# Float32 third tiles, ScalarE masked diagonals and a new early order in a CIN tower on one core

## The edit

- In blocks 0 to 4 the third tile of each half is multiplied in plain float32, from `products` and the unsplit weights `w0_ab_sb`, by one matmul instruction of the program; ScalarE and VectorE no longer split that tile there, and `multiply` also waits for the layer of the block before.
- In blocks 0 to 4 `diag` is made by four ScalarE activations, each with one column of the mask as its scale, in place of one VectorE multiplication.
- The looked up parts of block 0 are copied from PSUM into `parts` by three ScalarE copies; its three DMAs go.
- The order at the start is new: `hot_ids` and `hot_bounds` are loaded through ScalarE's queue; the row numbers of the later blocks and the first one-hot columns of chunk 1 stand behind the split of block 0; in `early_step` the split of block 1 stands ahead of the one-hot columns; the split of the dense operands moves from the start of step 1 to the end of step 6.

```diff
--- before.py
+++ after.py
@@ -67,10 +67,18 @@
 
 MADE = {0: [(1, 4), (1, 5), (1, 6)], 1: [(2, 0), (2, 1), (2, 2), (2, 3), (2, 4)],
         2: [(2, 5), (2, 6), (3, 0), (3, 1), (3, 2)], 3: [(3, 3), (3, 4), (3, 5), (3, 6)]}
+
+DENSE_STEP = CHUNK_BLOCKS + 2
 LOOKED_UP = {0: MADE[0], 2: MADE[1], 3: MADE[2][:2], 4: MADE[2][2:] + MADE[3]}
 TAKEN_OUT = {0: 1, 3: 2, 4: 3}
 IN_HEAD = [(1, 0), (1, 1), (1, 2), (1, 3)]
 RING = 10
+
+
+EXACT_BLOCKS = CHUNK_BLOCKS + 1
+
+
+SPREAD_BY_ACT = CHUNK_BLOCKS + 1
 
 
 def dlrm_cin_tower(nc, hot_tiles, table, id_first, id_rest, hot_table, hot_ids, hot_bounds, hot_iota,
@@ -177,6 +185,7 @@
         one_hot_ready = sem("one_hot_ready")
         one_hot_used = sem("one_hot_used")
         hot_ready = sem("hot_ready")
+        first_placed = sem("first_placed")
         select_loaded = sem("select_loaded")
         ident_loaded = sem("ident_loaded")
         w0_loaded = sem("w0_loaded")
@@ -260,8 +269,6 @@
         @block.sync
         def _(sp):
             sp.dma_start(id_first_sb[:], id_first).then_inc(ids_loaded, DMAS_IN)
-            sp.dma_start(hot_ids_sb[:], hot_ids).then_inc(hot_ids_loaded, DMAS_IN)
-            sp.dma_start(hot_bounds_sb[:], hot_bounds).then_inc(hot_ids_loaded, DMAS_IN)
             sp.dma_start(select_sb[:], select).then_inc(select_loaded, DMAS_IN)
             sp.wait_ge(hot_ids_step, 3)
             sp.dma_start(rows_dram.rearrange("u (c b) -> (u c) b", c=ID_ROWS), hot_rows[:]) \
@@ -291,7 +298,7 @@
                         .then_inc(hot_placed[k % CHUNK_BLOCKS], DMAS_IN)
 
             sp.wait_ge(zeroed, 1 + 2 * CHUNK_BLOCKS)
-            for n in range(CHUNK_BLOCKS):
+            for n in range(1, CHUNK_BLOCKS):
                 place_hot(n, n)
             sp.dma_start(wtop1_sb[:], wtop1).then_inc(top_loaded, DMAS_IN)
             sp.dma_start(b1_sb[:], b1).then_inc(top_loaded, DMAS_IN)
@@ -373,8 +380,6 @@
             dve.wait_ge(hot_split, 1)
             nc.vector.tensor_tensor(hot_left[:], hot_table_sb[:], hot_parts[:, :, 0, :], ALU.subtract) \
                 .then_inc(hot_left_ready, 1)
-            dve.wait_ge(rest_ids_loaded, DMAS_IN)
-            number_rows(id_rest_sb, rows_sb[:, CHUNK_BLOCKS:BLOCKS], 4)
             dve.wait_ge(w0_loaded, 2 * DMAS_IN)
             nc.vector.tensor_tensor(w0_ab_sb[:], w0_ab_sb[:], w0_ba_sb[:], ALU.add) \
                 .then_inc(w0_step, 1)
@@ -410,7 +415,11 @@
             def stack_parts(n, k, first):
 
                 dve.wait_ge(third_part, n + 1)
-                dve.wait_ge(hot_placed[k % CHUNK_BLOCKS], HOT_DMAS * (n // CHUNK_BLOCKS + 1))
+                if n:
+                    dve.wait_ge(hot_placed[k % CHUNK_BLOCKS],
+                                HOT_DMAS * (n // CHUNK_BLOCKS + (k % CHUNK_BLOCKS > 0)))
+                else:
+                    dve.wait_ge(first_placed, PARTS)
                 if not first:
                     dve.wait_ge(outer_done, 2 * (n - 1))
 
@@ -427,6 +436,8 @@
                     dve.wait_ge(outer_done, 2 * n + 2)
                 if not first:
                     dve.wait_ge(lo_ready, 4 * (n - 1) + 2 * h + 2)
+                    if n - 1 < EXACT_BLOCKS:
+                        dve.wait_ge(layer_done, 2 * (n - 1) + h + 1)
                 others = kept[k % 2]
                 second = outer_ps[:, 1 + h:2 + h, :]
                 nc.vector.tensor_tensor(products[h][:, PIECES[0], :], second.broadcast_to([P, 2, COLS]),
@@ -436,13 +447,14 @@
 
             def take_lo(n, h, first):
 
-                for i, tiles in enumerate(PIECES):
+                exact = n < EXACT_BLOCKS
+                for i, tiles in enumerate(PIECES[:1] if exact else PIECES):
                     dve.wait_ge(hi_ready, 4 * n + 2 * h + i + 1)
                     if not first:
                         dve.wait_ge(layer_done, 2 * (n - 1) + h + 1)
                     nc.vector.tensor_tensor(products_lo[h][:, tiles, :], products[h][:, tiles, :],
                                             products_hi[h][:, tiles, :].bitcast(F32),
-                                            ALU.subtract).then_inc(lo_ready, 1)
+                                            ALU.subtract).then_inc(lo_ready, 2 if exact else 1)
 
             def split_squares(n):
 
@@ -460,6 +472,13 @@
                 mine = masks_sb[:, 0:PER_TILE, None].broadcast_to([P, PER_TILE, GROUPS * SLOTS])
                 nc.vector.tensor_tensor(diag[k % 2][:], rows, mine, ALU.mult).then_inc(diag_ready, 1)
 
+            def split_dense():
+                for i, (all_, parts_, low) in enumerate(((wtop1_dense_sb, wtop1_dense_hl, slice(64, 96)),
+                                                         (dense_sb, dense_hl, slice(32, 64)))):
+                    dve.wait_ge(dense_rounded, i + 1)
+                    nc.vector.tensor_tensor(parts_[low], all_[low], parts_[low].bitcast(F32),
+                                            ALU.subtract).then_inc(dense_split, 1)
+
             def split(n, k, first):
                 take_rest(n, k, first)
                 take_third(n, k)
@@ -468,15 +487,16 @@
             def early_step(n):
 
                 take_lo(n, 1, n == 0)
+                take_rest(n + 1, n + 1, False)
                 split_squares(n)
+                take_third(n + 1, n + 1)
+                stack_parts(n + 1, n + 1, True)
                 for c, u in MADE[n]:
                     one_hot_columns(c, u)
-                take_rest(n + 1, n + 1, False)
-                take_third(n + 1, n + 1)
-                stack_parts(n + 1, n + 1, True)
                 multiply(n + 1, n + 1, 0, False)
                 take_lo(n + 1, 0, False)
-                spread_rows(n + 1, n + 1)
+                if n + 1 >= SPREAD_BY_ACT:
+                    spread_rows(n + 1, n + 1)
 
             def step(n, k, more=2):
 
@@ -495,7 +515,7 @@
                     take_lo(n + 1, 0, False)
                 if more > 1:
                     take_rest(n + 2, k + 2, False)
-                if more:
+                if more and n + 1 >= SPREAD_BY_ACT:
                     spread_rows(n + 1, k + 1)
                 if more > 1:
                     take_third(n + 2, k + 2)
@@ -504,23 +524,21 @@
                     one_hot_columns(c, u)
 
 
+            split(0, 0, True)
+            dve.wait_ge(rest_ids_loaded, DMAS_IN)
+            number_rows(id_rest_sb, rows_sb[:, CHUNK_BLOCKS:BLOCKS], 4)
             dve.wait_ge(rest_rows_spread, DMAS_IN)
             for c, u in IN_HEAD:
                 one_hot_columns(c, u)
-            split(0, 0, True)
             multiply(0, 0, 0, True)
             multiply(0, 0, 1, True)
             take_lo(0, 0, True)
-            spread_rows(0, 0)
             for n in range(EARLY):
                 early_step(n)
-            for i, (all_, parts_, low) in enumerate(((wtop1_dense_sb, wtop1_dense_hl, slice(64, 96)),
-                                                     (dense_sb, dense_hl, slice(32, 64)))):
-                dve.wait_ge(dense_rounded, i + 1)
-                nc.vector.tensor_tensor(parts_[low], all_[low], parts_[low].bitcast(F32),
-                                        ALU.subtract).then_inc(dense_split, 1)
             for n in range(EARLY, BLOCKS):
                 step(n, n, min(BLOCKS - 1 - n, 2))
+                if n == DENSE_STEP:
+                    split_dense()
             for g in (1, 3):
                 dve.wait_ge(sums_done, SUMS * (BLOCKS - 1) + g + 1)
                 nc.vector.tensor_copy(*copy_sums_args(BLOCKS - 1, CHUNKS - 1, g, last_sums(g))) \
@@ -556,12 +574,14 @@
                 copy(kept[k % 2][:, 1 + h, :], outer_ps[:, h, :]).then_inc(outer_ready, 1)
 
             def take_hi(n, h, first, pieces=(0, 1)):
-                for i in pieces:
+                exact = n < EXACT_BLOCKS
+                for i in pieces[:1] if exact and 0 in pieces else () if exact else pieces:
                     tiles = PIECES[i]
                     act.wait_ge(product_ready, 4 * n + 2 * h + i + 1)
                     if not first:
                         act.wait_ge(layer_done, 2 * (n - 1) + h + 1)
-                    copy(products_hi[h][:, tiles, :], products[h][:, tiles, :]).then_inc(hi_ready, 1)
+                    copy(products_hi[h][:, tiles, :], products[h][:, tiles, :]) \
+                        .then_inc(hi_ready, 2 if exact else 1)
 
             def square(n, k, first):
 
@@ -597,6 +617,16 @@
                     act.wait_ge(sums_done, SUMS * n)
                 copy(h1t[:].rearrange("p g h -> p (g h)"), turn_ps[:]).then_inc(h1t_ready, 1)
 
+            def spread_rows(n, k):
+
+                act.wait_ge(rows_done, n + 1)
+                if n > 1:
+                    act.wait_ge(sums_done, SUMS * (n - 1))
+                for t in range(PER_TILE):
+                    last = nc.scalar.activation(diag[k % 2][:, t, :], emb_rows_ps, ACT.Copy,
+                                                scale=masks_sb[:, t:t + 1])
+                last.then_inc(diag_ready, 1)
+
```

(43 more changed lines are left out.)

## What the kernel has to compute

```python
e = stack([tbl_f[ids[:, f]] for f in range(39)], axis=1)        # (512, 39, 16)
x0 = h = e
for W in (W0, W1):                                              # (128, 39*39), (128, 39*128)
    h = einsum('bfd,bqd,hfq->bhd', x0, h, W.reshape(128, 39, Hk))
    outs.append(h)
z = concatenate(outs, axis=1).sum(axis=2)                       # (512, 256)
h = concatenate([z, dense_ctx], axis=1)                         # (512, 272)
h = maximum(h @ W_top1 + b_top1, 0)                             # 512 wide
h = maximum(h @ W_top2 + b_top2, 0)                             # 256 wide
y = h @ W_top3                                                  # (512, 1)
```

## Where the time went without the edit

| | before |
|---|---|
| time, median of 3 runs | 248.4 us (248.09 to 248.78) |
| profiled execution: its time / span | 249.69 us / 247.8 us |
| mean granted TensorE clock | 0.938 |
| busy share of the span: PE / DVE / ACT / POOL | 81% / 74% / 62% / 55% |
| share of the chain that ended last: PE / DVE / issue / ACT | 65% / 9% / 4% / 3% |

### One profiled run, no edit

One profiled execution on the slowest core, in us unless ns is written; L12 is line 12 of the kernel. 1 busy time (PEld: TensorE's weight loads), 2 busy tenths in 40 slices (PEclk: granted clock), 3 DMA queues, 4 the chain that ended last, 5 costly groups with the idle time before them and its releaser, 6 DMA issues.

```text
span 247.8 us, 4110 instructions
## 1 busy us (share of the span) xinstructions
PE 200.5 (81%) x1456; PEld 156.0 (63%) x1472; DVE 182.8 (74%) x265; ACT 154.2 (62%) x314; POOL 136.6 (55%) x132
## 2 busy tenths in 40 slices
PE   0552761696666695999999989999999999999995
PEld 0231440554544464877878777877877787878994
DVE  2796996789999998469898777898887789850000
ACT  2512716474766767468787878688796779655203
POOL 3787777777878887878777787777700000000000
PEclk9975996599999798599999999999999999999999
DMA  6651592001000000001010000000000000000000
GB/s 196 198 136 15 142 392 76 14 9 14 7 5 9 8 10 8 10 7 13 7 10 6 12 7 9 10 9 11 7 1 0 3 0 3 0 0 4 0 0 3
DMA packets 10985, 8.49 MB, mean 34 GB/s; under 512 B 6547, under 2 KB 10003, under 8 KB 10836
## 3 DMA queue, kind: packets, MB, share of 16 engines
q1 hardware_dynamic: 6148, 5.70, 7.3%
q0 software_dynamic: 4096, 1.06, 4.8%
q10 hardware_dynamic: 720, 1.46, 1.8%
HBM read 7.85 MB, written 0.01 MB: 32 GB/s over the span
## 4 chain that ended last, share of the span: by engine, by line
PE 65%; DVE 9%; issue 4%; ACT 3%; ACTq 0%; DVEq 0%
PE top_ps L858 12%; PE h_ps L801 9%; PE sums_ps L833 8%; PE h_ps L802 8%; PE h_ps L808 7%; PE h_ps L986 4%; DVE one_hot L351 3%; PE outer_ps L790 3%; PE turn_ps L824 3%; PE top_ps L884 2%; DVE products L432 2%; ACT products_hi L532 2%; PE top_ps L871 2%; PE top_ps L876 1%; PE turn_ps L768 1%
## 5 line engine op out<-in xcount | busy, mean ns | idle before, releaser
L316 POOL DMA_INDIRECT emb<-table,rows_sb x128 | 136.4, 1066 | 42.1 <-issue 38.7
L443 DVE TENSOR_TENSOR products_lo<-products,products_hi 128x1024 fp32r<-128x1024 f32 x64 | 59.4, 955 | 22.3 <-ACT products_hi L532 22.3
L532 ACT ACTIVATE products_hi<-products 128x1024 fp32r<-128x1024 f32 x64 | 51.8, 838 | 15.9 <-DVE products L432 15.6
L801 PE MATMUL h_ps<-products_hi,w_hi 128*128 128x512 f32 x96 | 44.2, 460 | 5.9 <-ACT products_hi L532 5.9
L432 DVE TENSOR_TENSOR products<-outer_ps,kept 128x1024 f32<-128x1024 f32 x32 | 38.8, 1212 | 7.8 <-ACT kept L532 4.8
L802 PE MATMUL h_ps<-products_hi,w_lo 128*128 128x512 f32 x96 | 39.2, 408 | 0.0
L858 PE MATMUL top_ps<-sums,w_sb 128*128 128x128 f32 x234 | 32.8, 287 | 4.3 <-ACT hot_sb L532 2.7
L532 ACT ACTIVATE sums<-sums_ps 128x320 f32<-128x320 f32 x61 | 26.6, 437 | 14.8 <-PE sums_ps L833 13.7
L858 PEld LDWEIGHTS top_ps<-sums,w_sb 128*128 128x128 f32 x234 | 30.6, 199 | 4.9 <-issue 4.0
L808 PE MATMUL h_ps<-products_lo,w_hi 128*128 128x512 f32 x96 | 28.1, 400 | 0.6 <-DVE products_lo L443 0.5
L801 PEld LDWEIGHTS h_ps<-products_hi,w_hi 128*128 128x128 f32 x96 | 19.2, 200 | 14.2 <-ACT products_hi L532 5.5
(11 more groups left out here) (103 smaller groups left out, 256.3 us busy)
## 6 DMA issues: line engine op xcount, KB each, us to landing
w_sb<-w SPq DMA_DIRECT2D x1, 2496.0 KB, 10.0
emb<-table,rows_sb POOLq DMA_INDIRECT x128, 2.4
wtop_sb<-wtop SPq DMA_DIRECT2D x2, 512.0 KB, 3.8
parts<-hot_sb SPq DMA_DIRECT2D x48, 7.0 KB
hot_all<-rows_dram SPq DMA_DIRECT2D x1, 672.0 KB
sums<-hot_table ACTq DMA_DIRECT2D x1, 464.0 KB, 3.7
sums<-w_ab ACTq DMA_DIRECT2D x1, 448.0 KB, 4.9
sums<-w_ba ACTq DMA_DIRECT2D x1, 448.0 KB, 5.8
```

Of the source, the lines that this page charges most:

```text
L316: nc.gpsimd.indirect_dma_start(emb[k][:, j, :], None, table, bass.IndirectOffsetOnAxis(ap=rows_sb[:, n, j:j + 1], axis=0),).then_inc(gathe ...
L443: nc.vector.tensor_tensor(products_lo[h][:, tiles, :], products[h][:, tiles, :], products_hi[h][:, tiles, :].bitcast(F32), ALU.subtract).t ...
L532: return nc.scalar.activation(out_, in_, ACT.Copy)
L801: nc.tensor.matmul(h1_ps[:], w0_hi[:, w, :], hi, start=(w == 0), stop=False)
```

## Expected

VectorE was taken to bound steps 1 to 4 and TensorE from step 5 on; 6.6 + 3 + 2 + 1.5 - 1.2 = 11.9 us of gain, so 236.5 us. No range was given, only a slower case near 251 us.

## Measured

The edit saved 2.7% of the run time.

| | before | after |
|---|---|---|
| time, median | 248.6 us (248.1 to 248.8, 4 runs) | 241.7 us (241.3 to 242.2, 4 runs) |
| ratio to before | | 0.9727 (95% interval 0.9702 to 0.9752) |
| span of the profiled execution | 247.8 us | 238.8 us |
| mean granted TensorE clock there | 0.938 | 0.957 |
| chain that ended last: PE / DVE / issue / ACT | 65% / 9% / 4% / 3% | 61% / 5% / 4% / 5% |

The kernel is 6.9 us faster, where 11.9 us were forecast.

A forecast was written before the change was run, and what follows sets the result against it.

The forecast's parts named there:

- VectorE limits these steps: Steps 1 to 4: VectorE is the limit, 12.94 us busy of 13.50 us in step 3.
- each microsecond taken from VectorE in steps 1 to 4: VectorE relief counted as time: 2 us in each of steps 1, 2 and 3, 0.6 us in step 4, 6.6 us.
- The tiles: First five blocks: two third tiles leave VectorE, 0.6 us a half, 1.2 us a block.
- The diagonal: First five blocks: the masked diagonal leaves VectorE, 0.7 to 0.8 us more a block.
- The start: Before the early steps: 3 us up to block 1's products, 2 us dense split, 1.5 us copies and earlier one-hot columns.
- the dense split: At the start: it ends at 45.29 us on the chain, holds TensorE, and leaves the chain, saving 2 us.
- the copies: At the start: copies in place of the DMAs, with the earlier one-hot columns, give some 1.5 us.
- block 0: At the start: its smaller VectorE load, with block 1's split no longer behind one-hot columns, gives 3 us.
- The charge of 1.2 us for TensorE and step 6: Set against the gain: float32 tiles cost TensorE 0.2 us each, 2 us in all, mostly idle time; plus step 6.
- The rival: Steps 1 to 4: ScalarE's queue becomes the limit, 1.2 us of diagonal ahead of each `h_sb` copy; near 251 us, no chance given.
- ScalarE stays even: ScalarE loses two copies, gains four activations of about 0.3 us each, and stays within its slack.

## Looking back

### Why the prediction named the right limit and put the gain too high

**The main cause of the gain: the float32 third tiles take VectorE's time away where VectorE is the limit.** The kernel fell from 248.6 to 241.7 us (ratio 0.9727). With the new order alone, tiles and diagonal as before, the ratio was 0.9941 (0.9890 to 0.9992); with the float32 tiles added it was 0.9763 (0.9675 to 0.9851). So the tiles bring 1.8%, about 4.4 us, the order about 1.5 us, and the move of the diagonal to ScalarE about 0.9 us more (0.9763 to 0.9727, within the intervals). With only the float32 tiles taken out of the changed kernel the ratio was 0.9911 (0.9866 to 0.9955), 1.8% again.

**That VectorE limits these steps was right for steps 2 and 3.** (A step is counted from the first VectorE multiplication of a block's second half to that of the next block.) It was read from 12.94 us busy in the window from 72.00 to 85.50 us, which is not quite step 3; counted as here, step 3 has 11.98 us busy of 12.54, the same share. With matmuls of no use put into TensorE's idle gaps of the kernel before, TensorE's clock rose to 1.00 in steps 1 to 4, and steps 2, 3 and 4 still took 13.61, 12.55 and 11.05 us, as before. With the new order, the float32 tiles took 2.39 us from VectorE in steps 2 and 3, and the two got 2.52 us shorter. In step 4, where VectorE is busy 9.67 of 11.07 us, they took 0.52 us from it and the step got 0.07 us shorter: there VectorE was not the only limit.

**The step that failed: each microsecond taken from VectorE in steps 1 to 4 was counted as a microsecond of time**, 6.6 us in all. VectorE's busy time in them did fall by 5.94 us, but the steps became only 2.65 us shorter. By the traces the tiles gave 3.59 us of the 4.2 us counted for them, the diagonal 0.60 us of 2.4 us, and the new order made step 1 1.54 us longer, for which nothing had been counted. Part by part:

- *The tiles were sized well.* With the new order, they take 3.94 us from VectorE in steps 1 to 4, and the steps get 3.59 us shorter (53.87 to 50.28).
- *The diagonal was the term mis-sized.* It was counted at 0.7 to 0.8 us a step. On VectorE it had filled a wait: while an embedding is split into its three parts, VectorE must wait 0.38 us for ScalarE's copy of the second part before it makes the third, and the diagonal stood just there. Taking it away shortens steps 2 and 3 by 0.28 us each at full clock, not 0.8. On ScalarE it stands with 1.23 us ahead of the `h_sb` copy that releases TensorE, opens TensorE's gap ahead of the transposes from 1.3 to 2.5 us, and at the end of step 4 VectorE, being ahead, waits 1.44 us for `products_hi` instead of 0.50. With TensorE's gaps filled in both, steps 1 to 4 take 47.84 us with the diagonal on ScalarE and 47.89 us on VectorE, so its worth there is nil at full clock. A little more lies at the start: from the first multiplication of block 0 to step 1 the kernel takes 16.11 us with it and 16.53 us without.
- *The half clock was not counted.* Once VectorE is lighter, TensorE's stretches at 1.2 GHz after its waits come onto the chain. With the gaps filled, steps 1 to 4 of the changed kernel took 47.84 us instead of 49.68, 1.0 us of it in step 1 and 0.9 us in step 3, and the whole kernel 239.2 us, 0.9613 of before, where the change had 0.9727; the kernel before gained nothing clear of noise from the same filling (0.9996, 0.9942 to 1.0049).

**The start was forecast at 6.5 us** for the new order, the dense split, the copies and block 0. Step 1 did begin 6.0 us earlier: 3.6 us with the order alone, 1.7 us more with the float32 tiles and 0.7 us more with the diagonal on ScalarE. That this sum is near does not confirm its terms, as no run takes the order apart. And with the order alone, 1.5 of the 3.6 us were lost in step 1 itself (16.65 us instead of 15.11): at the opening of step 1 TensorE runs at half clock in both kernels, but with the order alone it began its transposes 0.5 us later against VectorE and stayed at half clock longer, so that its work up to the second half of the block took 6.83 us instead of 5.81, and VectorE waited 2.09 us instead of 0.65 for its product. An earlier start was counted as if the step behind it kept its length.

**The charge of 1.2 us for TensorE and step 6 was of the right size for step 6.** The dense split in its new place makes steps 6 and 7 together 0.8 us longer (21.57 to 22.39). A float32 tile takes 1.05 us at full clock, against 0.69 us for three float32r passes, so 0.36 us more and not 0.2, and 1.71 us at half clock; how much of that costs time no run shows apart from what the tiles save.

**The rival**, that ScalarE's queue ahead of `h_sb` would become the limit and make the kernel slower, near 251 us, came half true: the chain does pass through the four activations now, and the diagonal's relief is lost to them, but the tiles' relief is not. That ScalarE stays even was right for its busy time (34.82 to 35.37 us in steps 1 to 4); what counted was which copy waits behind the activations.

What stays open: the float32 tiles also take a copy of 0.5 us per tile from ScalarE, and no run separates this from VectorE's relief. How much of the 1.5 us lost in step 1 by the order alone is clock was not run in that kernel. The nearest pair points to the clock: from the start of step 1 to the first multiplication of block 2 it takes 7.24 us, the kernel before 5.83 us, and with the float32 tiles added 7.09 us; with the gaps filled the last two take 5.26 and 5.32 us. And in the profiled executions step 5 took 13.53 us after the change and 15.02 us with the gaps filled, so that how much the filling brings to the whole kernel is less sure than what it brings to steps 1 to 4.

### What to carry to other kernels

Before an operation is taken off the engine that limits, look at what stands next to it on that engine's timeline: where it fills a wait for another engine, its removal leaves the wait, and only the difference is saved. Where an operation goes to another engine's in-order queue, look at what waits behind it there; here four short activations ahead of the copy that releases TensorE cost as much in steps 1 to 4 as they saved (47.84 against 47.89 us). And when the limiting engine is made lighter, half-clock stretches of TensorE that cost nothing before can come onto the chain, as they did here in steps 1 and 3, so size the gain by the clock that TensorE is granted behind its waits.

### What the runs showed of the hardware that was not expected

The half clock falls unevenly: in the kernel before, a TensorE wait of 2.27 us ahead of the transposes left them at 0.66 us (full clock, step 2's end), and one of 2.26 us a step later was followed by transposes of 1.12 us (half clock). Step 5, with the same work, took 12.06 us at a granted clock of 1.00 in the kernel before with its gaps filled, 13.53 us at 0.90 after the change, and 15.01 us at 0.81 in the kernel before. This is of the size of the spread of one program's time between executions (246.1 to 249.8 us for the kernel before), so a difference of two single traces must be read step by step.
